# Home transfers signalled in smaller pieces, the second layer's routing of part two in fewer blocks, retention's reload ten blocks later

## The chip, the cores and the metric

The kernel runs on one core of one Trainium2 chip. The metric is the device time of one execution in microseconds. A core has five engines that run their own instruction streams and meet at semaphores: TensorE (PE; its weight loads are shown as PEld), VectorE (DVE), ScalarE (ACT), GpSimd (POOL) and SyncE (SP), which here only issues DMAs. "SPq" and "ACTq" are DMAs issued from SP and ACT.

## The reference, cut to what matters

`x` is 32 x 256 tokens of 128 features. Four layers follow one another, each added to `x` after a layer norm; the second and the fourth are the same mixture of experts with the same weights.

```
x = x + linear_attention(layernorm(x))
x = x + moe(layernorm(x))          # experts0
x = x + retention(layernorm(x))
x = x + moe(layernorm(x))          # experts1

def moe(x):                        # 8192 tokens, 8 experts, 128 -> 512 -> 128
    logits  = (x @ wg_red.T) @ wg_unit.T
    gates   = softmax(logits);  e = argmax(gates);  score = max(gates)
    for each expert e: out += (e chosen) * (gelu(x @ w1[e] + b1[e]) @ w2[e] + b2[e])
    return out * score
```

Only the chosen expert of a token is needed, so the kernel sorts the tokens by expert and computes each token once.

## The kernel before, in words

**Tiles.** The tokens are 64 tiles of 128 rows, held in `row` in on-chip memory (128 features, 8 gate columns, mean, 1/std, score, token number). For a mixture layer they are sorted by expert into 78 blocks of 128 places in DRAM (`xdisp`). Sorting is done in two parts, each with its own blocks: in the first mixture layer 32 and 32 tiles (blocks 0 to 38 and 39 to 77), in the second 24 and 40 tiles (blocks 0 to 30 and 31 to 77; `SPLIT` is the first block of part two).

**Routing (class `Route`).** For a part, DVE computes the logits and the shifted logits (`logits`, L319 to L322) and the one-hot choice (`choose`, L328 to L332); ACT takes the exponentials (`exponentials`, L298) and DVE the scores from them (L345, L346); PE counts the one-hots in two products (`counts`, L304, L305), DVE copies them (`take_counts`, L337, L339), makes running sums (`running`, L353 to L364), the place of every token (`places`, L371 to L375) and the table that says which expert a block belongs to (`block_map`). Every DVE step waits for the one before it. Then POOL sends each tile's rows to their places, one indirect DMA a tile (`scatter`, L291). Part one is routed during the layer before; part two is routed inside the blocks of its own layer, between DVE's block work, at blocks 3, 4, 5, 6, 7 and 9 (`routing`), with the exponentials on ACT in block 3 and the counts on PE in block 5.

**A block (function `experts`).** SP loads the block's rows into `xb`, a ring of 8 (L1103), so it waits until block j - 8 is finished before it issues block j; at `SPLIT` it also waits until part two is scattered. DVE normalises (L1232), PE transposes (L1132), DVE copies (L1239), PE multiplies with the first weights (L1140, 8 matmul records), ACT takes the gelu (L1189), PE multiplies with the second weights (L1150, 8 records), DVE adds the bias (L1244), scales and adds the row (L1255) and in the first mixture layer takes statistics (L1261). ACT loads the weights of block j + 3 (L1198, 258 KB). In iteration j PE does the transpose of j + 1, the hidden product of j and the result of j - 2; DVE finishes j - 2.

**Home.** POOL sends finished blocks back to their tokens' rows with one indirect DMA a block (`finished`, L1118): in the first mixture layer to `xres` in DRAM, in the second to the output. It begins with this only after the 32 or 40 scatters of part two. Finished rows wait in `yo`, a ring of 42 blocks (47 in the second mixture layer). The home DMAs count on a few semaphores: in the first mixture layer blocks 0 to 19, 20 to 38 and 39 to 77 have one each (`back["cuts"]`). When the ring comes round (`reused`), DVE waits until a whole such piece is home, at block 42 for blocks 0 to 19 and at block 62 for 20 to 38.

**Retention's first steps inside the first mixture layer.** Retention works on batches b of two tiles. Its first steps are put between the last blocks of experts0: after block j each engine calls `early(left)` with `left` = 78 - j. SP waits for the home transfers of blocks 0 to 38 (`rows_home`, L1322) and reloads `row` from `xres` in pieces of eight tiles, 568 KB each (`load_rows`, L1328). POOL takes the root for the first eight tiles (`row_root`, L1455 to L1466), DVE normalises (`normalised`, L1841), PE transposes and projects (L1543, L1552), ACT copies, DVE rotates (`turn`, `rotate`, `running_sum`), and a product operand is split into three bf16 parts: ACT `high` (L1750), POOL `rest_of` (L1470) and `weigh` (L1476), ACT `middle` (L1756), POOL `low` (L1482). The orders within each engine are written out by hand. After the last block SP stacks batch 0 (L1401, L1406), waits until all 78 blocks are home, issues two more row loads, and stacks batch 1, which PE needs for that batch's scores (L1585).

## Time and profile before

| | us |
|---|---|
| median of three runs (lowest, highest) | 1368.19 (1364.23, 1372.37) |
| the profiled execution's own time | 1365.57 |
| its span, first to last instruction | 1363.8 |
| PE, DVE, ACT, POOL busy | 1136.5, 1035.8, 891.0, 811.1 |
| first mixture layer's blocks, first transpose to last statistics | 608.3 to 801.5 |
| second mixture layer's blocks, first transpose to last home issue | 1171.7 to 1357.1 |

The profile is of one execution. Its page has the busy time by engine, the span in 40 slices, and the chain of work that ended last. Busy time in one stage says little about another, so the stage in question is read in the views of waits and in the timeline, where each group of instructions has its start, its length and what ended the idle time ahead of it.

### The profile page before, as it was taken

The page shows a single profiled execution, that of the slowest core. Times are in us where ns is not written, and L with a number is a line of the kernel's source. Part 1 is how long each engine was busy: PE and PEld are TensorE (multiplying, and loading weights), DVE is VectorE, ACT ScalarE, POOL GpSimd, SP SyncE. Part 2 cuts the span into 40 slices and gives each one's busy share as a digit, 9 for nine tenths or more (in the row PEclk, how much of TensorE's full clock was granted, in tenths as well). Part 3 has the DMA queues.
Part 4 walks back from the last instruction along what each step waited for, and adds up shares of the span by engine and source line. Part 5 has one row for each costly group of instructions (what it writes and reads, how often), then busy time and mean ns, then how long its engine had stood idle before and what let it go on. Part 6 is the DMA issues. An engine that isn't in the chain of part 4 may idle for free.

```text
span 1363.8 us, 36087 instructions
## 1 busy us (share of the span) xinstructions
PE 1136.5 (83%) x10747; PEld 863.6 (63%) x10747; DVE 1035.8 (76%) x2745; ACT 891.0 (65%) x2091; POOL 811.1 (59%) x1161
## 2 busy tenths in 40 slices
PE   2877777777777888878996978999999998786997
PEld 2444444444444555447996866777777776686996
DVE  1999999999999989886674756778788675463664
ACT  2999999999968989865553443554545444343553
POOL 6444545454536666302777546788877887457775
PEclk8899999999979999789998998999989898798998
DMA  4998743334434324614767555334334343254663
GB/s 100 230 224 242 173 69 69 69 69 69 70 48 88 81 64 87 134 38 156 233 223 218 170 150 145 111 111 121 113 105 113 111 113 97 91 185 160 215 222 123
DMA packets 183511, 177.58 MB, mean 130 GB/s; under 512 B 24940, under 2 KB 150153, under 8 KB 182993
## 3 DMA queue, kind: packets, MB, share of 16 engines
q1 hardware_dynamic: 151680, 116.37, 35.5%
q10 hardware_dynamic: 22608, 41.29, 8.7%
q0 software_dynamic: 9088, 18.25, 4.5%
q8 instruction: 69, 1.13, 0.4%
q14 instruction: 66, 0.53, 0.1%
HBM read 79.69 MB, written 56.84 MB: 100 GB/s over the span
## 4 chain that ended last, share of the span: by engine, by line
PE 42%; issue 14%; POOL 13%; ACT 12%; DVE 10%; DMA 3%; SPq 2%; DVEq 1%; ACTq 1%; POOLq 0%
PE bank L1140 10%; PE bank L1150 9%; ACT a_ex L884 6%; POOL xdisp L291 3%; ACT a_neg L877 3%; DVE a_qphi L966 3%; PE bank L702 3%; PE bank L1552 2%; PE bank L740 2%; PE bank L1653 2%; POOL r_fac L1486 2%; PE bank L1132 1%; PE bank L1604 1%; DVE a_kphi L966 1%; PE bank L1628 1%
## 5 line engine op out<-in xcount | busy, mean ns | idle before, releaser
L884 ACT ACTIVATE a_ex<-a_neg 128x512 f32<-128x512 f32 x512 | 306.2, 629 | 2.2 <-DVE a_neg L952 2.1
L1189 ACT ACTIVATE f_hT<-bank,wc 128x128 f32<-128x128 f32 x624 | 177.8, 368 | 166.0 <-PE bank L1140 144.7
L877 ACT ACTIVATE a_neg<-bank 128x512 f32<-128x512 f32 x288 | 172.8, 600 | 55.3 <-PE bank L702 42.4
L602 POOL TENSOR_TENSOR a_rest<-a_qk,a_parts 128x512 f32<-128x512 f32 x32 | 37.2, 1161 | 239.3 <-ACT a_parts L853 239.3
L1140 PE MATMUL bank<-f_xT,wc 128*128 128x128 f32 x1248 | 172.5, 283 | 7.1 <-DMA wc<-w1b 2.2
L966 DVE SCALAR_TENSOR_TENSOR a_kphi<-bank,a_ex 128x512 f32<-128x512 f32 x256 | 169.1, 681 | 8.2 <-ACT a_ex L884 5.5
L966 DVE SCALAR_TENSOR_TENSOR a_qphi<-bank,a_ex 128x512 f32<-128x512 f32 x256 | 171.3, 680 | 2.0 <-ACT a_ex L884 1.9
L291 POOL DMA_INDIRECT xdisp<-row,posi x128 | 126.1, 985 | 78.0 <-DVE posi L375 42.3
L1150 PE MATMUL bank<-w2s,f_hT 128*128 x1248 | 171.7, 281 | 0.7 <-issue 0.4
L952 DVE TENSOR_SCALAR a_neg<-bank 128x512 f32<-128x512 f32 x224 | 153.0, 683 | 25.0 <-PE bank L702 20.3
L702 PE MATMUL bank<-a_pstk,a_stk 96*128 96x256 bf16 x512 | 100.7, 292 | 81.1 <-DVE a_qphi L966 48.5
L1140 PEld LDWEIGHTS bank<-f_xT,wc 128*128 128x128 f32 x1248 | 158.7, 199 | 10.1 <-issue 7.1
L1150 PEld LDWEIGHTS bank<-w2s,f_hT 128*128 128x128 f32 x1248 | 155.1, 192 | 2.6 <-issue 1.7
L1244 DVE TENSOR_TENSOR yb<-bank,b2bc 128x136 f32<-128x136 f32 (+1 forms) x156 | 46.1, 295 | 115.7 <-PE bank L1150 110.5
L702 PEld LDWEIGHTS bank<-a_pstk,a_stk 96*128 96x128 bf16 x512 | 39.6, 101 | 132.5 <-DVE a_qphi L966 50.4
L1486 POOL TENSOR_TENSOR r_fac<-r_ms,mhalf 128x16 f32<-128x16 f32 x32 | 93.5, 2920 | 29.1 <-DVE r_ms L1878 29.0
L705 PE MATMUL bank<-a_stk,a_pstk 96*128 96x256 bf16 x512 | 93.2, 278 | 10.5 <-DVE a_qphi L966 8.7
L1118 POOL DMA_INDIRECT xres<-yo,oi x78 | 77.1, 988 | 37.0 <-DVE yo L1261 19.3
L1118 POOL DMA_INDIRECT out<-yo,oi x78 | 76.9, 986 | 26.2 <-issue 21.1
L740 PE MATMUL bank<-a_qphi,a_kvS 128*32 128x256 f32 x1024 | 87.1, 416 | 0.0
L1738 ACT COPY r_v<-bank 128x512 f32<-128x512 f32 x32 | 18.7, 586 | 102.3 <-PE bank L1572 102.3
L717 PE MATMUL bank<-a_kphi,a_v 128*32 128x128 f32 x2048 | 83.7, 283 | 0.0
(210 smaller groups left out, 2610.4 us busy)
## 6 DMA issues: line engine op xcount, KB each, us to landing
wc<-w1b ACTq DMA_DIRECT2D x156, 258.0 KB
a_stk<-a_bounce SPq DMA_DIRECT2D x192, 128.0 KB, 4.6
r_stk<-r_bounce SPq DMA_DIRECT2D x384, 64.0 KB
a_bounce<-a_parts SPq DMA_DIRECT2D x32, 384.0 KB, 2.3
r_bounce<-r_parts SPq DMA_DIRECT2D x96, 128.0 KB, 2.3
xdisp<-zrow SPq DMA_DIRECT2D x26, 429.0 KB, 7.9
xb<-xdisp SPq DMA_DIRECT2D x156, 71.5 KB
row<-xres SPq DMA_DIRECT2D x8, 568.0 KB, 4.9
```

The lines of the kernel that those rows point to most:

```text
L291: pool.indirect_dma_start(self.moe["xdisp"][self.layer], bass.IndirectOffsetOnAxis(ap=self.moe["posi"][:, i:i + 1], axis=0), self.buf["row ...
L702: last = nc.tensor.matmul(dst, stk[:, p, pair, 1, t * P:(t + 1) * P], pstk[:, 2 * pair:2 * pair + 2, :], start=True, stop=True)
L740: last = nc.tensor.matmul(AT_BANK[CT * r:CT * (r + 1), g * 256:(g + 1) * 256], kvS[:, 4 * k + r, :], qphi[:, 2 * k + r // 2, r % 2 * 256:( ...
L877: nc.scalar.activation(neg[:, s % 4, :], RING[s % 4][:], ACT.Relu, scale=-1.0).then_inc(neg_act, 1)
L884: nc.scalar.activation(ex[:, s % 4, :], neg[:, s % 4, :], ACT.Exp, scale=-1.0 if s % 2 == 0 or s == 9 else 1.0).then_inc(expd, 1)
L952: nc.vector.tensor_scalar_min(neg[:, s % 4, :], RING[s % 4][:], 0.0).then_inc(neg_dve, 1)
L966: nc.vector.scalar_tensor_tensor(dst, RING[s % 4][:], 0.0, ex[:, s % 4, :], ALU.max, ALU.add).then_inc(phi, 1)
L1118: pool.indirect_dma_start(back["rows"], bass.IndirectOffsetOnAxis(ap=oi[:, at:at + 1], axis=0), yo[:, at, :], None, bounds_check=NT * P - ...
L1140: last = nc.tensor.matmul(h_bank[j % 2][:, k * P:(k + 1) * P], wc[:, j % WB, k * P:(k + 1) * P], xT[:, j % 3, :], start=True, stop=True)
L1150: last = nc.tensor.matmul(y_bank[j % 2][:, None, 0:width], hT[:, j % HB, k * P:(k + 1) * P], moe["w2s"][:, ds(e * HC + k, 1), 0:width], st ...
L1189: nc.scalar.activation(hT[:, j % HB, k * P:(k + 1) * P], h_bank[j % 2][:, k * P:(k + 1) * P], ACT.Gelu, bias=wc[:, j % WB, HID + k:HID + k ...
L1486: nc.gpsimd.tensor_tensor(fac[:], ms[:], buf["mhalf"][:, 0:TPB * RH], ALU.pow).then_inc(root, 1)
```

## The change

Three edits and their consequences. (1) The home transfers of blocks 0 to 19 of the first mixture layer get two semaphores, 0 to 9 and 10 to 19. (2) In the second mixture layer the routing steps of part two stand at blocks 2, 3, 3, 3, 4 and 6 instead of 3, 4, 5, 6, 7 and 9; the exponentials on ACT stand in block 2 and the counts on PE in block 3. The first mixture layer keeps its places. (3) Retention's reload waits until 15 blocks are left instead of 25, with one piece after each of four blocks in a row instead of every other block; the other early steps of all engines are moved with it, POOL's first root four blocks ahead (32 blocks left instead of 28), and the `middle` step of batch 1 is moved behind the last block on ACT.

```diff
-        back = dict(rows=xres, cuts=(20, 39), out=[sem(f"rows_out{i}") for i in range(3)], ...
+        back = dict(rows=xres, cuts=(10, 20, 39), out=[sem(f"rows_out{i}") for i in range(4)], ...
@@ experts
+    STEPS = (3, 4, 5, 6, 7, 9) if const else (2, 3, 3, 3, 4, 6)
@@ experts, tensor
-                if j == BASE + 5:
+                if j == BASE + STEPS[2]:
                     route.counts(pe, 1, TOTALS, RANKS)
@@ experts, scalar
-                if j == BASE + 3:
+                if j == BASE + STEPS[0]:
                     route.exponentials(act, 1)
@@ experts, vector: routing(i)
-            if i == 3:
+            if i == STEPS[0]:
                 route.logits(dve, 1)
                 route.choose(dve, 1)
-            if i == 4:
+            if i == STEPS[1]:
                 route.scores(dve, 1)
-            if i == 5:
+            if i == STEPS[2]:
                 route.take_counts(dve, 1, TOTALS, RANKS)
-            if i == 6:
+            if i == STEPS[3]:
                 route.running(dve, 1)
-            if i == 7:
+            if i == STEPS[4]:
                 route.places(dve, 1)
-            if i == 9:
+            if i == STEPS[5]:
                 route.block_map(dve, 1)
@@ retention, sync: early(left)
-            if left == 25:
+            if left == 15:
                 rows_home(sp, before, back, 0)
-            if left in (25, 23, 21, 19):
-                g = (25 - left) // 2
-                load_rows(sp, buf, back, g, min(g, 1))
+            if 12 <= left <= 15:
+                load_rows(sp, buf, back, 15 - left, min(15 - left, 1))
@@ retention, gpsimd: early(left)
-            if left == 28:
+            if left == 32:
                 row_root(0)
-            if left == 15:
+            if left == 16:
                 rest_of(0)
                 weigh(0, 0)
-            if left == 13:
+            if left == 14:
                 low(0)
-            if left == 7:
+            if left == 5:
                 rest_of(1)
                 weigh(1, 1)
-            if left == 5:
+            if left == 1:
                 low(1)
@@ retention, tensor: early(left), the values of left
-   norm_transposes(0) 18, project(0) 16 and 14, norm_transposes(1) 13, project(1) 11 and 9, norm_transposes(2) 6
+   norm_transposes(0) 15, project(0) 13 and 11, norm_transposes(1) 9, project(1) 8 and 5, norm_transposes(2) 4
@@ retention, scalar: early(left), the values of left
-   copy_xnT(0) 18, copy_xnT(1) 13, high(0) 12, middle(0) 10, high(1) 4, middle(1) 2
+   copy_xnT(0) 15, high(0) and copy_xnT(1) 9, middle(0) 8, high(1) 3, middle(1) at the start of main
@@ retention, vector: early(left), the values of left
-   normalised(0) 21, normalised(1) 17, turn(0, 0) 16, turn(0, 1) and rotate(0) 14, normalised(2) 12, turn(1, 0) 11, turn(1, 1) and rotate(1) 9
+   normalised(0) 17, normalised(1) 14, turn(0, 0) 13, turn(0, 1) and rotate(0) 11, normalised(2) 8, turn(1, 0) 7, turn(1, 1) and rotate(1) 5
```

## Rows read from the trace of the kernel before

**Rows 1.** The page: shares of the chain that ended last, by engine.
```profile
PE 42%; issue 14%; POOL 13%; ACT 12%; DVE 10%; DMA 3%; SPq 2%; DVEq 1%; ACTq 1%; POOLq 0%
```

**Rows 2.** Waits, 606 to 820 us: us in total, times, longest.
```profile
DVE f_xn L1232 <- DMA xb<-xdisp: 10.9, 1, 10.9
```

**Rows 3.** Waits of SP's queue, 700 to 760 us.
```profile
SPq L1322 <- DMA xres<-yo,oi: 11.8, 1, 11.8
```

**Rows 4.** Waits, 1185 to 1364 us.
```profile
DVE f_xn L1232 <- DMA xb<-xdisp: 12.3, 1, 12.3
```

**Rows 5.** The home transfers: ns min/median/max, first and last start in us.
```profile
L1118 POOL DMA_INDIRECT xres<-yo,oi x78: 966/983/1121, 680.4 to 803.2; - x78
L1118 POOL DMA_INDIRECT out<-yo,oi x78: 980/983/1084, 1254.3 to 1356.1; - x78
```

**Rows 6.** Timeline, 715 to 755 us: start, length, engine, line, [idle before, releaser].
```profile
725.25 0.28 DVE L1261 BATCH_NORM_STATS2 yo<-yo 128x6 f32<-128x128 f32 x1
...
731.79 0.38 SPq L1328 DMA_DIRECT2D row<-xres  x1
...
737.61 1.91 PE L1140 MATMUL bank<-f_xT,wc 128*128 128x128 f32 x8
...
743.36 1.06 PE L1140 MATMUL bank<-f_xT,wc 128*128 128x128 f32 x8
...
746.02 0.37 POOL L1455 TENSOR_TENSOR g_both<-row 128x16 f32<-128x16 f32 x1
...
747.99 1.80 POOL L1466 TENSOR_TENSOR row<-g_var,mhalf 128x8 f32<-128x8 f32 x1
...
751.16 1.13 PE L1140 MATMUL bank<-f_xT,wc 128*128 128x128 f32 x8 [1.49 <-issue]
```

**Rows 7.** The row loads (L1328), eight in all.
```profile
DMA to landing us min/median/max: 3.9/4.9/5.7
```

**Rows 8.** Two stretches: us, busy us (x) of five engines, clock, DMA share, GB/s.
```profile
695.00:719.00 24.00, 24.00 (x209) 23.84 (x209) 16.15 (x72) 14.12 (x51) 18.43 (x19) 1.00 0.71 222
...
737.00:747.00 10.00, 9.66 (x67) 9.66 (x68) 5.39 (x25) 4.03 (x15) 7.70 (x12) 0.77 0.91 257
```

**Rows 9.** Timeline of POOL, retention's pieces for batch 0.
```profile
774.38 1.18 POOL L1470 TENSOR_TENSOR r_rest<-r_qk,r_parts 128x512 f32<-128x512 f32 x1
775.49 0.86 POOL L1476 TENSOR_TENSOR r_prod<-r_qk,zrow 128x256 f32<-128x256 f32 x1
...
779.10 1.18 POOL L1482 TENSOR_TENSOR r_parts<-r_rest,r_parts 128x512 bf16<-128x512 f32 x1
```

**Rows 10.** Timeline, the end of the first mixture layer (DVE, SP, PE).
```profile
801.22 0.29 DVE L1261 BATCH_NORM_STATS2 yo<-yo 128x6 f32<-128x128 f32 x1
...
805.33 1.01 SPq L1328 DMA_DIRECT2D row<-xres  x2
...
821.60 0.61 PE L1585 MATMUL bank<-r_stk 96*128 96x256 bf16 x2 [7.54 <-DMA r_stk<-r_bounce]
```

**Rows 11.** Timeline of the second mixture layer's routing (DVE, then POOL).
```profile
1183.25 0.35 DVE L1255 SCALAR_TENSOR_TENSOR yo<-yb,xb 128x128 f32<-128x128 f32 x1
...
1185.42 0.48 DVE L319 TENSOR_TENSOR t<-row 128x320 f32<-128x320 f32 x1
...
1188.03 0.49 DVE L332 TENSOR_TENSOR oh<-t,m 128x320 f32<-128x320 f32 x1
...
1193.84 0.29 DVE L1244 TENSOR_TENSOR yb<-bank,b2bc 128x128 f32<-128x128 f32 x1 [2.77 <-PE bank L1150]
...
1194.44 0.48 DVE L337 COPY t<-bank 128x320 f32<-128x320 f32 x1
...
1196.34 0.82 DVE L353 TENSOR_TENSOR_SCAN upto<-ones,t 128x320 f32<-128x320 f32 x1
...
1200.44 0.78 DVE L371 TENSOR_TENSOR rank<-rank,upto 128x320 f32<-128x320 f32 x1
...
1203.29 1.12 POOL L291 DMA_INDIRECT xdisp<-row,posi  x1 [24.18 <-DVE posi L375]
```

More of the change, by code:

```diff
@@ L97, in build @@
         route1 = Route(nc, buf, moe, route_sems, 1, 24)
-        back = dict(rows=xres, cuts=(20, 39), out=[sem(f"rows_out{i}") for i in range(3)], loaded=[sem(f"rows_in{i}") for i in range(3)])
+        back = dict(rows=xres, cuts=(10, 20, 39), out=[sem(f"rows_out{i}") for i in range(4)], loaded=[sem(f"rows_in{i}") for i in range(3)])
         final = dict(rows=out.rearrange("p t d -> (p t) d"), cuts=(31,), out=[sem(f"final_out{i}") for i in range(2)])
@@ L1687, in early @@
         def early(left):
-            if left == 18:
+            if left == 15:
                 pe.wait_ge(flow["const"], 16 * len(const))
                 norm_transposes(0, 0)
-            if left == 16:
+            if left == 13:
                 project(0, 0, 0)
-            if left == 14:
+            if left == 11:
                 project(0, 0, 1)
-            if left == 13:
+            if left == 9:
                 norm_transposes(1, 1)
-            if left == 11:
+            if left == 8:
                 project(1, 1, 0)
-            if left == 9:
+            if left == 5:
                 project(1, 1, 1)
-            if left == 6:
+            if left == 4:
                 norm_transposes(2, 0)
@@ L1804, in early @@
         def early(left):
-            if left == 18:
+            if left == 15:
                 copy_xnT(0, 0)
-            if left == 13:
+            if left == 9:
+                high(0, 0)
                 copy_xnT(1, 1)
-            if left == 12:
-                high(0, 0)
-            if left == 10:
+            if left == 8:
                 middle(0)
-            if left == 4:
+            if left == 3:
                 high(1, 1)
-            if left == 2:
-                middle(1)
         def main(begin):
+            middle(1)
             copy_v(0, 0)
@@ L1939, in early @@
         def early(left):
-            if left == 21:
+            if left == 17:
                 dve.wait_ge(bulk["zero"][1], 16 * ZCHUNKS)
                 normalised(0)
-            if left == 17:
+            if left == 14:
                 normalised(1)
-            if left == 16:
+            if left == 13:
                 turn(0, 0)
-            if left == 14:
+            if left == 11:
                 turn(0, 1)
@@ L1950, in early @@
                 running_sum(0)
-            if left == 12:
+            if left == 8:
                 normalised(2)
-            if left == 11:
+            if left == 7:
                 turn(1, 0)
-            if left == 9:
+            if left == 5:
                 turn(1, 1)
```

## The prediction

> **What bounds the kernel now.** I read the chain by engine first: PE holds 42% of it, POOL, ACT and DVE 10 to 13% each [rows 1]. No engine bounds the whole, so a single stall in one stage is worth its full length where every engine stands still for it. The waits of the two mixture stages show one such stall each: DVE waits 10.9 us for a block's rows in the first [rows 2] and 12.3 us in the second [rows 4]. Both times the block ring is empty because SP, which loads it, is held.
>
> In the first, SP stands 11.8 us on the home transfers of blocks 0 to 38 (L1322) before it may reload rows for retention [rows 3]. POOL began the home transfers at 680.4 and needs 803.2 - 680.4 = 122.8 us for 77 steps, 1.29 us each while it never waits [rows 5]; block 38 starts at 680.4 + 38 x 1.29 = 729.4 and lands 2.1 us later (the last one starts at 803.2, and SP passes its wait for it at 805.33 [rows 5, 10]). The reload starts at 731.79 [rows 6].
>
> In the second, block 31 waits for the last of 40 scatters. POOL starts them at 1203.29, after 24.18 us of waiting for the places of part two [rows 11], and starts the first home transfer right behind them, at 1254.3 [rows 5]: 51.0 us for 40, 1.27 each. From there its 78 home transfers run to 1356.1, at 101.8/77 = 1.32 us, nearly without a pause, to the end of the kernel. So in this stage both the block chain (through the stall) and POOL's chain hang on the time at which the places are known.
>
> **Part 1, home transfers in pieces of 10 and 10.** DVE waits at block 42 for block 9 instead of block 19. DVE takes statistics of block 48 at 725.25 [rows 6]; at 209/17 = 12.3 blocks in 24 us, 1.95 us a block (17 PE records each) [rows 8], block 42 stands at 713.5. Block 19 is home at 680.4 + 24.5 + 2.1 = 707.0. The wait is over 6 us before it is asked for, so a finer signal gives 0. Below, it adds one semaphore wait of DVE at block 52; block 19 is long home then. Part 1: 0, between -0.1 and +0.1.
>
> **Part 2, routing of the second layer.** DVE can start the logits behind block 78 + 0 instead of 78 + 1: 1183.25 + 0.35, thus 1183.6 instead of 1185.42, 1.8 us earlier [rows 11]. Now the sum of what follows, in the new order, all from [rows 11]:
> - logits and choice: 1185.42 to 1188.03 + 0.49 = 3.1 us, to 1186.7.
> - PE's counts now stand ahead of the next hidden product and result, and both wait for the choice. Before, from the choice (1188.52) to the bias behind the counts (1193.84) it was 5.3 us, of which 0.5 was PE waiting for a normalised block that is there in the new order. So 4.8 us, to 1191.5, and 0.6 for bias and finish (1193.84 to 1194.44), to 1192.1.
> - scores: 1.0 us (two DVE steps of 0.5, hidden in the gap before, not shown in a row; I take the size of the neighbouring steps); copies of the counts 1.0 (two of 0.48); running sums from 1196.34 to about 1198.7, 2.4 us. To 1196.5.
> - the ordinary work of one block, 1200.44 - 1196.34 - 2.4 = 1.7 us, of which 0.5 was a wait: 1.2 to 1.7. To 1198.0.
> - places: 1200.44 to 1203.29, less POOL's start, 2.6 us. To 1200.6, and POOL at 1200.9.
> The old chain had four blocks of ordinary work in it, the new one two, but with PE's counts fully exposed. POOL starts the scatters 1203.29 - 1200.9 = 2.4 us earlier; with the other reading of the one-block term 2.9. I take 2.7. The ends: 0 if the exponentials on ACT (between two gelus, each change of function costs a table load, and DVE's scores wait for them) or PE's counts take the whole advance; 5 if PE's counts overlap the ordinary work as before. What it costs PE (about 4 us of idle in blocks 2 to 4) is covered by the stall at block 31, which is 12.3 us [rows 4]; without that cover it would come off. The stall shrinks by the same 2.7, all later blocks and all home transfers move by it. DVE's ring wait at block 47 is for blocks 0 to 30, and both sides of it move together: nothing new there.
>
> **Part 3, the reload ten blocks later.** What goes: the wait of 10.9 us [rows 2]; the slow restart behind it, since at 737.61 eight products take 1.91 us and at 743.36 1.06 [rows 6], the granted clock being 0.77 of full over these 10 us against 1.00 in the steady stretch [rows 8], which is 0.23 x 10 = 2.3 us; and the 1.5 us that PE stood at 749.7 for nothing that the profile shows, while the fourth reload was moving [rows 6]. Sum 14.7 us. The last statistics, at 801.22 [rows 10], would stand at 786.5 if nothing new were waited for. The early pieces of PE, ACT and DVE are the same in number, so their own time stays.
>
> What comes, step by step. Block 55's statistics: 725.25 + 7 x 1.95 = 738.9. SP issues block 63's rows at 739.3 and the first reload at 739.7 (block 38 is home since 731.5, so that wait is nothing). It lands 4.9 us later [rows 7], at 744.6. POOL's root now stands behind block 46's home transfer, which ends at 680.4 + 46 x 1.29 + 1.0 = 740.7. **So a new wait appears: POOL stands 3.9 us for the reload**, and behind it in POOL's queue are 31 home transfers. The root takes 746.02 to 749.79, 3.8 us [rows 6] (it only moves from block 50). It ends at 748.4.
> DVE normalises the first retention batch after finishing block 59, at 725.25 + 10 x 1.95 + 1 = 745.8 and waits until 748.4: 2.6 us, and PE, which is one block ahead, loses about 2.5 of them.
> Four reloads now go out in four blocks. In the steady stretch the DMA engines are 0.71 busy at 222 GB/s; at 257 GB/s they are 0.91 busy [rows 8], so 568 KB is 568/(257/0.91) = 2.0 us of all engines; four make 8.0 us, and four blocks leave 0.29 x 4 x 1.95 = 2.3 free. 5.7 us of transfers pile up. The rings take part of that (weights are asked for three blocks, 5.9 us, ahead), and PE's 2.5 us stand takes part, since nothing new is asked for then. How much, no row shows: I take 1 us of extra stall, nearer to the lower end as a single reload beside running blocks cost PE at most the 1.49 us above, between 0 and 5.7. DVE and PE then end at 786.5 + 2.5 + 1 = 790.0.
> POOL: home transfer of block 47 at 748.6; 30 more at 1.29, 38.7; rest and weigh twice, low once before the last: 2 x 2.04 + 1.18 = 5.3, with overlap 5.0 [rows 9]. The last one starts at 792.3. Its waits for ACT's high and middle parts have passed by then or cost less than 1 us, since POOL is late, not ACT: POOL reaches `rest_of(0)` at 748.6 + 15 x 1.29 = 768, and ACT makes the high part in iteration 69, in which DVE takes block 66's statistics: 725.25 + 18 x 1.95 = 760.4, and 3.5 of new stall and up to 3 of the early pieces' own work on top, 764 to 767.
> **So the new bound of the stage is POOL, 2 us behind DVE.** It matters because of what hangs on the last home transfer: SP waits for it, issues two row loads (805.33) and only then stacks batch 1, for which PE waits 7.54 us, until 821.60 [rows 10]. That is 18.4 us behind the last home transfer's start, and SP's steps there are unchanged. Retention moves by 803.2 - 792.3 = 10.9 us. `low(1)` and `middle(1)` come behind the last block now, but at 794 and 788, while SP asks for the low part some 8 us after the home wait: no cost. I take 10.9. Bounds: 7.2 if the whole pile of DMA shows on PE (786.5 + 2.5 + 5.7 + 1.1 for the last home transfer = 795.8, less 803.2); 13.5 if POOL does not wait and PE's side decides.
>
> By the Trainium skill ("DMA: Bandwidth & Descriptors", section "Issuing engines are not separate DMA queues"), DMAs started by the scalar, sync or gpsimd engine all run on the same 16 DMA engines and interleave. This speaks against four reloads in a row, as weights (ACT), block rows (SP) and home transfers (POOL) then all slow down; the trace agrees so far as the share goes from 0.71 to 0.91 with two reloads in 10 us. It is the mechanism of the second rival below, which is reckoned from rows.
>
> **Sum.** 0 + 2.7 + 10.9 = 13.6 us. The profiled execution took 1365.57, so 1352.0; the median of the three runs is 2.6 above it, and the forecast as a median is 1368.2 - 13.6 = 1354.6 us. A change of 0.5% (6.8 us) is about what a measurement can tell from none.
>
> **Rivals**, each as a median:
> 1. The four reloads bind: the pile of 5.7 us goes fully into the block chain. 7.2 + 2.7 = 9.9 us, 1358.3. For it: PE's unexplained stop of 1.49 us beside a single reload [rows 6]. Against: the slack of the rings.
> 2. The second layer gains nothing, since packing exposes the counts and the exponentials: 10.9 us, 1357.3. For it: each step waits for another engine. Against: 1.8 us of the advance is just the earlier start.
> 3. POOL is not late (the reload lands sooner or homes run faster) and the routing's counts overlap: 13.5 + 4 = 17.5 us, 1350.7.
> 4. **Slower.** The 31 home transfers behind POOL's new wait run beside the reloads and slow down. Each us per transfer is 31 us, for nothing else in the stage hides POOL once it is last. The whole gain of 13.6 is used up at 13.6/31 = 0.44, that is from 1.73 us a transfer on; at 1.9 it is 5.3 us slower, 1373.5. For it: POOL's queue is 15 blocks behind at its worst and no cover is left. Against: in 737 to 747 with a share of 0.91 the transfers before kept their 1.29.
> 5. The change doesn't do what it says: SP is still held at block 63, because the home transfers of blocks 0 to 38 are not signalled earlier. Then the stall only moves, and 2.7 us are left, 1365.5. Against: 731.5 against 739.7.
>
> **Chances.** Forecast 0.54, rival 1 0.18, rival 2 0.10, rival 3 0.09, rival 4 0.04, rival 5 0.05. All but the last two are faster by over 6.8 us, though the lower edge of rival 1 touches it: faster 0.88, same 0.08, slower 0.04. The range reaches from rival 3 to rival 1 with 2 to 3 us for the scatter of the runs (the three before span 8 us): 1349.5 to 1361.0.
>
> **What would show it.** In the profile after: no wait of SP in L1322 for the first piece and no DVE wait for rows of about 11 us near 726; clock 1.00 there; POOL idle 3 to 4 us ahead of L1455 at about 744; last home start near 792, PE's L1585 of batch 1 near 811. In the second layer POOL's first scatter of part two 2.7 us nearer to the layer's first transpose, and the wait for block 31's rows 9 to 10 us instead of 12.3. It would be wrong if PE shows new stops of several us in blocks 63 to 70 with DMA share near 1, if POOL's home transfers take over 1.5 us each, or if the distance from the last home start to L1585 is not 18.4 us.

## The result, and the profile after

The changed kernel takes 1358.55 us (median of 20 runs, 1348.06 to 1368.81); the kernel before, 1368.86 (20 runs, 1360.89 to 1375.09). The ratio is 0.9925, 95% interval 0.9907 to 0.9942: 10.3 us faster, between 7.9 and 12.7. The forecast was 13.6 us faster and 1354.6 us, with a range of 1349.5 to 1361.0: the time lies in the range, and the gain is smaller than forecast by more than the interval allows. A second series of the same kernel (e12 below) gave a ratio of 0.9901 (0.9866 to 0.9936), 13.6 us. The profiled execution took 1353.54 us with a span of 1351.7, against 1365.57 and 1363.8.

Single executions of the same kernel differ by up to 21 us, which is more than the change. So the stages are compared by the distance between two instructions of one trace. New line numbers are one higher in `experts` (L1103 is L1104, L1118 is L1119, L1132 is L1133, L1140 is L1141, L1261 is L1262, L1328 is L1329).

**First mixture layer.** The waits of SP's queue between 700 and 765 us hold no line of L1322 any more, where 11.8 us stood [rows 3]:
```profile
SPq L1104 <- DVE yo L1262: 43.7, 24, 3.9
```
The waits between 741 and 776 us (us in total, times, longest) name what came in its place; against [rows 2] there is no wait of DVE for a block's rows:
```profile
POOL g_both L1455 <- DMA row<-xres: 5.0, 1, 5.0
...
DVE xn L1839 <- POOL row L1466: 3.6, 1, 3.6
PE bank L1133 <- DVE f_xn L1233: 3.5, 2, 2.8
```
These three are one chain: the reload holds POOL's root, the root holds DVE's first retention batch, and DVE's next block holds PE. The timeline shows it, with the last home transfer and the end of the stage below it (to be read against [rows 6, 10]):
```profile
741.51 0.41 SPq L1329 DMA_DIRECT2D row<-xres  x1
...
747.91 0.22 POOL L1455 TENSOR_TENSOR g_both<-row 128x16 f32<-128x16 f32 x1 [5.00 <-DMA row<-xres]
...
749.73 1.68 POOL L1466 TENSOR_TENSOR row<-g_var,mhalf 128x8 f32<-128x8 f32 x1
751.51 0.60 DVE L1839 TENSOR_SCALAR xn<-row 128x128 f32<-128x128 f32 x2 [3.59 <-POOL row L1466]
752.76 0.33 PE L1133 MATMUL bank<-ident,f_xn 128*128 128x128 f32 x1 [2.79 <-DVE f_xn L1233]
...
788.52 0.97 POOL L1119 DMA_INDIRECT xres<-yo,oi  x1 [1.40 <-DVE yo L1262]
790.45 0.97 POOL L1119 DMA_INDIRECT xres<-yo,oi  x1 [0.96 <-DVE yo L1262]
...
794.64 0.29 DVE L1262 BATCH_NORM_STATS2 yo<-yo 128x6 f32<-128x128 f32 x1
...
797.40 0.98 POOL L1119 DMA_INDIRECT xres<-yo,oi  x1 [0.30 <-issue]
799.53 1.01 SPq L1329 DMA_DIRECT2D row<-xres  x2
...
814.31 0.39 PE L1585 MATMUL bank<-r_stk 96*128 96x256 bf16 x2 [2.58 <-DMA r_stk<-r_bounce]
```
At 788.52 and 790.45 (blocks 72 and 73) POOL waits for DVE again: it has caught up. The first reload was issued at 741.51 and let POOL go at 747.91, 6.4 us later, where the prediction took 4.9. PE's wait for batch 1's stack is 2.58 us instead of 7.54. Two stretches of the same trace (us; busy us of PE, PEld, DVE, ACT, POOL; granted clock, DMA share, GB/s; columns as in [rows 8]):
```profile
741.00:753.00 12.00, 8.22 (x65) 7.41 (x64) 5.68 (x28) 4.57 (x16) 5.73 (x12) 1.00 0.97 279
753.00:760.00 7.00, 7.00 (x49) 7.00 (x49) 3.44 (x17) 2.89 (x10) 5.48 (x6) 0.76 0.73 227
```
With four reloads in a row the DMA engines are 0.97 busy, and behind PE's stop the granted clock is 0.76 for 7 us. In e3, e8 and e12, which have the same code here, the DMA share ahead of the same stop is as high (0.95 to 1.01 over 7 us), but the slow clock behind it is not there. These are the 7 us behind the stop (2.94, 2.04 and 2.07 us long) in e3, e12 and e9:
```profile
752.43:759.43 7.00, 7.00 (x58) 6.85 (x59) 5.30 (x24) 3.80 (x13) 5.25 (x6) 1.00 0.89 274
747.20:754.20 7.00, 7.00 (x58) 6.85 (x59) 4.76 (x20) 3.79 (x13) 5.24 (x6) 1.00 0.99 303
751.20:758.20 7.00, 7.00 (x47) 7.00 (x48) 3.42 (x17) 2.66 (x9) 5.24 (x6) 0.76 0.38 116
```

**Second mixture layer.** The waits between 1170 and 1352 us, against 12.3 us [rows 4] and 24.18 us [rows 11]:
```profile
POOL xdisp L291 <- DVE posi L375: 20.1, 1, 20.1
...
DVE f_xn L1233 <- DMA xb<-xdisp: 7.1, 1, 7.1
```
The routing's chain, as [rows 11]:
```profile
1173.77 0.48 DVE L319 TENSOR_TENSOR t<-row 128x320 f32<-128x320 f32 x1
...
1176.92 1.13 PE L304 MATMUL bank<-oh,ones 128*128 128x320 f32 x2 [3.80 <-DVE oh L332]
...
1181.86 0.29 DVE L1245 TENSOR_TENSOR yb<-bank,b2bc 128x128 f32<-128x128 f32 x1 [4.54 <-PE bank L1151]
...
1183.41 0.49 DVE L337 COPY t<-bank 128x320 f32<-128x320 f32 x1
...
1184.22 0.81 DVE L353 TENSOR_TENSOR_SCAN upto<-ones,t 128x320 f32<-128x320 f32 x1
...
1188.07 0.77 DVE L371 TENSOR_TENSOR rank<-rank,upto 128x320 f32<-128x320 f32 x1
...
1190.92 1.12 POOL L291 DMA_INDIRECT xdisp<-row,posi  x1 [20.10 <-DVE posi L375]
```
From the logits to the first scatter it is 17.2 us, before 17.9. These two traces ran the start of the layer at different granted clocks, though, and at the same clock the chain did not get shorter (the table of clocks below). The exposed part shows: PE stands 3.80 us for the choice, then DVE 4.54 us for PE.

### The profile page after: what moved, and what is told of

It reads as the page before. It is cut to its first block, busy times and chain, and to the rows that moved or that the text cites. A ratio compares the mean times of both kernels' runs of the same rounds, so it can differ in the third digit from the quotient of the medians.

```text
span 1351.7 us, 36088 instructions
## 1 busy us (share of the span) xinstructions
PE 1145.1 (85%) x10747; PEld 866.1 (64%) x10747; DVE 1036.8 (77%) x2745; ACT 891.6 (66%) x2091; POOL 812.9 (60%) x1161
## 4 chain that ended last, share of the span: by engine, by line
PE 33%; POOL 28%; issue 25%; DVE 5%; ACT 4%; DMA 2%; SPq 1%; DVEq 0%; POOLq 0%; ACTq 0%
PE bank L1141 8%; PE bank L1151 8%; POOL xdisp L291 5%; POOL a_rest L602 3%; POOL a_parts L608 2%; POOL r_fac L1486 2%; PE bank L1552 2%; PE bank L1653 2%; POOL rstd L427 2%; POOL row L615 1%; POOL a_parts L606 1%; PE bank L1604 1%; POOL xn L439 1%; POOL row L284 1%; SPq L1407 1%
## 5 line engine op out<-in xcount | busy, mean ns | idle before, releaser
L1141 PE MATMUL bank<-f_xT,wc 128*128 128x128 f32 x1248 | 172.4, 283 | 5.4 <-DMA wc<-w1b 2.2
L1141 PEld LDWEIGHTS bank<-f_xT,wc 128*128 128x128 f32 x1248 | 158.4, 199 | 8.2 <-issue 5.4
L1119 POOL DMA_INDIRECT xres<-yo,oi x78 | 78.0, 1001 | 25.0 <-issue 20.5
L1119 POOL DMA_INDIRECT out<-yo,oi x78 | 77.0, 987 | 26.5 <-issue 21.5
```

The source lines that it names most:

```text
L1119: pool.indirect_dma_start(back["rows"], bass.IndirectOffsetOnAxis(ap=oi[:, at:at + 1], axis=0), yo[:, at, :], None, bounds_check=NT * P - ...
L1141: last = nc.tensor.matmul(h_bank[j % 2][:, k * P:(k + 1) * P], wc[:, j % WB, k * P:(k + 1) * P], xT[:, j % 3, :], start=True, stop=True)
```

## The experiments

The table has the distances from the traces. A to D count from the first mixture layer's first transpose: A home transfer of block 47, B last statistics of DVE, C last home transfer, D scores of batch 1, E scores of batch 9. F and G count from the second mixture layer's first transpose: F first scatter of part two, G first transpose of block 31. "Device" is the ratio to the kernel before in the same series.

| kernel | A | B | C | D | E | F | G | device (95%) |
|---|---|---|---|---|---|---|---|---|
| before | 132.9 | 193.0 | 194.9 | 213.3 | 298.7 | 31.6 | 85.9 | |
| changed | 141.5 | 184.6 | 187.3 | 204.2 | 288.1 | 27.5 | 81.7 | 0.9925 (0.9907 to 0.9942) |
| e1, cuts alone | 132.9 | 192.4 | 194.4 | 212.4 | 297.3 | 28.7 | 83.2 | 1.0008 (0.998 to 1.0036) |
| e2, routing alone | 132.7 | 192.8 | 194.7 | 213.1 | 297.9 | 27.0 | 81.1 | 0.9969 (0.994 to 0.9999) |
| e3, reload alone | 141.2 | 183.5 | 186.3 | 204.0 | 289.2 | 31.7 | 86.0 | 0.9919 (0.9888 to 0.995) |
| e4, reloads every other block | 140.4 | 182.7 | 185.5 | 203.5 | 292.9 | 29.8 | 85.0 | 0.9944 (0.9912 to 0.9975) |
| e5, reload at 19 left | 136.5 | 184.2 | 186.9 | 203.7 | 288.1 | 26.8 | 81.2 | 0.9918 (0.9883 to 0.9952) |
| e6, stack first | 139.0 | 181.8 | 184.5 | 194.4 | 286.2 | 29.7 | 85.1 | 0.9933 (0.99 to 0.9967) |
| e7, root at 27 left | 130.5 | 183.0 | 185.8 | 202.9 | 287.0 | 27.5 | 81.8 | 0.9941 (0.9903 to 0.9978) |
| e8, routing looser | 141.8 | 184.1 | 186.8 | 203.7 | 288.0 | 24.9 | 79.5 | 0.9902 (0.9867 to 0.9936) |
| e9, one piece | 141.7 | 184.8 | 187.5 | 204.3 | 292.7 | 29.8 | 85.7 | 0.995 (0.9911 to 0.9988) |
| e10, e5 spread and e8 | 136.6 | 181.7 | 184.4 | 202.5 | 288.4 | 27.2 | 82.6 | 0.9905 (0.9873 to 0.9937) |
| e11, e10 and e6 | 136.8 | 182.9 | 185.7 | 195.6 | 287.8 | 26.9 | 81.3 | 0.9891 (0.9857 to 0.9925) |
| e12, changed again | 140.7 | 183.3 | 186.0 | 203.2 | 289.4 | 26.9 | 82.7 | 0.9901 (0.9866 to 0.9936) |

Four traces have the changed kernel's first mixture layer and the order behind it unaltered (changed, e3, e8, e12): B lies from 183.3 to 184.6, C from 186.0 to 187.3, D from 203.2 to 204.2. e6's edit begins behind the last block, so its B and C are those of the same code too, and they are 181.8 and 184.5, in a trace whose home transfers start 2.6 us sooner from the beginning. Three have the layer of before (before, e1, e2; e1's finer cuts move nothing there): D from 212.4 to 213.3. That is how far one code's numbers scatter.

**The clock at the start of the second layer.** F and G scatter by up to 3 us between traces with the same places of the routing. The granted clock sorts them. These are the first 9.5 us of the layer, ahead of the first step that the edit moves, in the kernel before, e1, the changed kernel, e4 and e12:
```profile
1171.74:1181.24 9.50, 7.87 (x35) 7.49 (x36) 3.21 (x13) 3.83 (x10) 4.49 (x9) 0.50 0.30 114
1177.22:1186.72 9.50, 7.87 (x45) 7.45 (x46) 3.21 (x13) 4.04 (x11) 4.49 (x9) 0.64 0.31 114
1163.43:1172.93 9.50, 7.87 (x45) 7.40 (x45) 3.21 (x13) 4.39 (x13) 4.52 (x9) 0.64 0.31 114
1168.77:1178.27 9.50, 7.87 (x35) 7.49 (x36) 3.20 (x13) 3.83 (x10) 4.48 (x9) 0.50 0.31 114
1162.93:1172.43 9.50, 7.26 (x46) 6.22 (x45) 3.50 (x15) 5.39 (x15) 4.50 (x9) 0.87 0.38 141
```
A clock of 0.50 is the lower of its two levels (1.2 of 2.4 GHz) all the time, the others are mixtures of both. All 14 traces by that clock, in us from the layer's first transpose. "Chain" is the time from the logits (L319) to the first scatter. The old places of the routing are blocks 3, 4, 5, 6, 7, 9, the packed ones 2, 3, 3, 3, 4, 6, the looser ones (e8) 2, 3, 4, 4, 5, 7:

| clock, places | traces | logits | chain | F | G | last home transfer |
|---|---|---|---|---|---|---|
| 0.50, old | before, e3 | 13.7, 13.8 | 17.9, 17.9 | 31.6, 31.7 | 85.9, 86.0 | 184.4, 187.6 |
| 0.50, packed | e4, e6, e9 | 11.7, 11.7, 11.7 | 18.1, 18.0, 18.1 | 29.8, 29.7, 29.8 | 85.0, 85.1, 85.7 | 184.4, 186.9, 184.3 |
| 0.50, looser | e11 | 11.9 | 15.1 | 26.9 | 81.3 | 183.3 |
| 0.64, old | e1 | 12.3 | 16.4 | 28.7 | 83.2 | 180.7 |
| 0.64, packed | changed, e7 | 10.3, 10.4 | 17.2, 17.2 | 27.5, 27.5 | 81.7, 81.8 | 180.6, 180.8 |
| 0.64, looser | e10 | 10.4 | 16.7 | 27.2 | 82.6 | 184.8 |
| 0.86 to 0.87, packed | e2, e5, e12 | 9.8, 9.7, 9.8 | 17.1, 17.1, 17.1 | 27.0, 26.8, 26.9 | 81.1, 81.2, 82.7 | 179.9, 180.0, 185.3 |
| 0.87, looser | e8 | 9.8 | 15.1 | 24.9 | 79.5 | 182.4 |

At the same clock the packed places bring the logits 2.0 us sooner and make the chain 0.1 to 0.8 us longer, so F gains 1.2 (at 0.64) to 1.9 (at 0.50), and G 0.2 to 1.5. At the last home transfer nothing of it is left: 184.4 in the kernel before and 184.4 and 184.3 in e4 and e9; 180.7 in e1 and 180.6 and 180.8 in the changed kernel and e7. Only between e3 and e6, which both have a longer end, are there 0.7 us. The timeline of POOL shows what holds the end, in the kernel before and in the changed one (block 72 in both):
```profile
1347.95 0.98 POOL L1118 DMA_INDIRECT out<-yo,oi  x1 [0.92 <-DVE yo L1255]
...
1335.86 0.98 POOL L1119 DMA_INDIRECT out<-yo,oi  x1 [0.91 <-DVE yo L1256]
```
POOL has caught up with the blocks by then and waits for DVE; in all 14 traces this transfer starts 0.8 us behind DVE's work on its block. So the last home transfers follow the block chain and no longer the first scatter. The groups are small and were formed after the fact. The longer end of e3, e6 and e12 (3 to 5 us more than others in their group) goes with no edit.

**e1, the cuts alone.**
```diff
-        back = dict(rows=xres, cuts=(20, 39), ...
+        back = dict(rows=xres, cuts=(10, 20, 39), ...
```


> The kernel before with edit 1 alone (home transfers of blocks 0 to 19 on two semaphores). My theory: the signal for block 19 is there 6 us before DVE asks, so nothing moves: ratio 1.000 within 0.003, SP's 11.8 us wait stays. Rival (the finer signal frees the ring earlier): 1 to 2 us faster.


The ratio is 1.0008, within 0.3 to 0.4% either way, and SP's wait (queue waits, 700 to 765 us) is still there:
```profile
SPq L1322 <- DMA xres<-yo,oi: 10.4, 1, 10.4
```
As expected: the finer signal moves nothing by itself.

**e2, the routing alone**: the kernel before with the STEPS line of the diff and the five places that read it.

> The kernel before with edit 2 alone (second layer's routing of part two at blocks 2, 3, 3, 3, 4, 6). The changed kernel's profile has POOL's first scatter of part two 27.5 us behind the layer's first transpose, against 31.6 before. Theory: this edit alone gives all of that, 3.5 to 4 us of device time, since block 31 and POOL's home transfers both hang on it; wait for block 31's rows 7 to 8 us instead of 12.3. Rival (PE's exposed counts give it back): under 1.5 us.


The wait for block 31's rows (waits, 1160 to 1300 us) shrank, by a little more than the expected 7 to 8 us left:
```profile
DVE f_xn L1233 <- DMA xb<-xdisp: 6.5, 1, 6.5
```
The device time fell by 0.31%, 4.2 us, from next to nothing to 8.2, so the rival of under 1.5 us is not ruled out. The 4.1 us between F of the two profiles shown are not the edit's alone: e1, with the old places, has F at 28.7. Plain means over all traces (old places 30.7, packed 28.1) say 2.5, but mix the clocks; at the same clock it is 1.2 to 1.9, and nothing at the end of the layer.

**e3, the reload and the early steps alone**: the changed kernel with the old cuts and the old places of the routing.

> The kernel before with edit 3 alone (reload and all early steps later). Theory: batch 1's scores (L1585) come 9 us nearer to the first mixture layer's first transpose, as in the changed kernel, and the device time falls by 8 to 10 us, since retention's rounds behind it are unchanged. Together with the edit of the routing it adds up to the whole change (about 12 in profiles). Rival (the two edits share one slack, or retention gives part of it back): under 6 us.


D at 204.0 and a ratio of 0.9919, 11.1 us (6.8 to 15.3), where 8 to 10 were expected. The whole change has 0.9925 and 0.9901, so within the intervals this edit is all of the gain, and what the routing adds to it can't be told. The rival of under 6 us is out.

**e4, the reloads every other block.**
```diff
-            if 12 <= left <= 15:
-                load_rows(sp, buf, back, 15 - left, min(15 - left, 1))
+            if left in (15, 13, 11, 9):      # pieces 0, 1, 2, 3
+                load_rows(...)
```


> The changed kernel with the four reloads after blocks 63, 65, 67, 69 (15, 13, 11, 9 left) instead of four blocks in a row. Theory (POOL's chain of home transfers behind its wait for the first reload bounds the stage): the first piece lands about 1 us sooner, the last home transfer and L1585 move by 0 to 1.5 us, DVE's last statistics by 2 to 4. Rival (the pile of transfers bounds it): L1585 moves by 3 us or more and the time falls by as much.


D moved by 0.7 us, B by 1.9, which is no more than one code's scatter. The ratio, 0.9944, is not better than the changed kernel's, and E is 292.9, 3.5 to 4.9 us later than in the four traces above: the scores of batch 4 come 13.3 us behind those of batch 3, in the changed kernel 10.1. So the late pieces seem to be paid for in retention; what makes batch 4 wait was not looked into. The rival, that the pile of transfers bounds D, found no support; e9 asks it more sharply.

**e9, one piece only** (the other three are issued behind batch 0's stack).
```diff
+            if left == 15:
+                load_rows(sp, buf, back, 0, 0)
...
             stack(0, 0, 1)
+            for g in (1, 2, 3):
+                load_rows(sp, buf, back, g, 1)
             rows_home(sp, before, back, 1)
```


> The changed kernel with only the first reload (8 tiles) behind block 63; the other three are issued after batch 0 is stacked. Times from the first mixture layer's first transpose. Theory (the three further pieces cost the block chain what the prediction called the pile): the DMA share around the reload falls from 0.97 to 0.8, DVE's last statistics come 2 to 3 us sooner than 184.6, and the last home transfer with them, as POOL has caught up with DVE by block 72. Rival (the block chain's extra time is the root's wait and the early steps packed into 15 blocks): under 1 us.


The same two stretches as in the changed kernel:
```profile
741.00:753.00 12.00, 8.94 (x72) 8.34 (x71) 6.18 (x28) 5.04 (x19) 5.37 (x11) 0.98 0.64 194
753.00:760.00 7.00, 7.00 (x48) 6.85 (x47) 3.87 (x18) 3.27 (x12) 5.48 (x6) 0.80 0.51 163
```
The DMA share fell from 0.97 to 0.64, and B did not move (184.8), nor did the slow clock behind the stop. My theory fell: while POOL and DVE wait for the first piece, the other three cost the blocks nothing that shows. Put at the seam they do cost: E is 292.7, 3 to 5 us later than in the changed kernel.

**e5, the reload at 19 to 16 blocks left.**
```diff
-            if left == 15:
+            if left == 19:
                 rows_home(sp, before, back, 0)
-            if 12 <= left <= 15:
-                load_rows(sp, buf, back, 15 - left, min(15 - left, 1))
+            if left in (19, 18, 17, 16):     # pieces 0, 1, 2, 3
+                load_rows(...)
```


> The changed kernel with the reload at 19, 18, 17, 16 blocks left instead of 15 to 12; all else, POOL's root at 32 left too, as in the changed kernel. Times from the layer's first transpose. Theory (POOL's 5.0 us and DVE's 3.6 us wait for the first piece are the price of the late reload): both waits go, home transfer 47 at 136 to 137 instead of 141.5, DVE's last statistics at 181 instead of 184.6, last home transfer 183 to 184 instead of 187.3, batch 1's scores 200 to 201 instead of 204.2; device time 3 to 4 us below the changed kernel. Rival (the home transfers of blocks 0 to 38 are not back yet and SP is held again): a wait of SP of over 1 us and a DVE wait for rows, no gain.


A came at 136.5 as expected, and both waits for the reload are gone. But B and C did not move (184.2, 186.9), and the ratio, 0.9918, is that of the changed kernel within its interval, not 3 to 4 us below it. The waits of 728 to 800 us name two successors: POOL stands 4.9 us ahead of `rest_of`, which by the program waits for ACT's high part (the profile names DVE's statistics here, and ACT for the same wait in e7), and DVE waits 1.0 us for a block's rows:
```profile
POOL r_rest L1470 <- DVE yo L1262: 4.9, 1, 4.9
...
DVE f_xn L1233 <- DMA xb<-xdisp: 1.0, 1, 1.0
```
In 737 to 750 us of this trace the DMA share is 1.01 and PE's clock 0.87:
```profile
737.00:750.00 13.00, 11.23 (x79) 10.86 (x80) 6.45 (x30) 4.65 (x17) 10.40 (x16) 0.87 1.01 317
```
So here, where nobody waits for the reload, the blocks are disturbed: DVE's wait for rows is followed by a stop of PE of 1.89 us at 738.77. That the four in a row did it is likely, not shown. SP's waits show no L1322: the rival is out.

**e7, the root at 27 blocks left.**
```diff
-            if left == 32:
+            if left == 27:
                 row_root(0)
```


> The changed kernel with POOL's first root at 27 blocks left instead of 32. Theory that POOL's chain alone bounds the stage: its 5.0 us wait goes, home transfer 47 at 133, last one 182 to 183, batch 1's scores at 200. Theory that DVE and PE are close behind: DVE waits about 2 us longer for the root (5.5 instead of 3.6), its last statistics come at 186 to 187 instead of 184.6, the last home transfer at 187 to 189 and the scores do not move by more than 1 us.


The waits of 728 to 800 us:
```profile
POOL r_rest L1470 <- ACT r_parts L1750: 4.9, 1, 4.9
...
DVE xn L1839 <- POOL row L1466: 3.3, 1, 3.3
...
POOL g_both L1455 <- DMA row<-xres: 1.1, 1, 1.1
```
POOL's 5.0 us for the reload became 1.1, and 4.9 us for ACT's high part came up later: POOL had only been late enough not to notice it. POOL started 2.6 us sooner in this trace by itself (block 46 at 129.2 against 131.9), so A's 130.5 is 8.4 sooner by the edit. C, at 185.8, lies within the scatter of the unchanged code (184.5 to 187.3). POOL's chain alone does not bound the stage. The cost that I expected on DVE did not come: it waits 3.3 us for the root, not 5.5, and B is 183.0, not 186 to 187.

**e6, batch 1 stacked first.**
```diff
             stack(0, 0, 1)
+            stack(1, 1, 1)
             rows_home(sp, before, back, 1)
             load_rows(sp, buf, back, 4, 2)
             load_rows(sp, buf, back, 5, 2)
-            stack(1, 1, 1)
             load_rows(sp, buf, back, 6, 2)
```


> The changed kernel with SP stacking batch 1 before it waits for the home transfers of blocks 39 to 77 (then the four reloads). Prediction's claim: batch 1's scores hang on the last home transfer, 17 to 18 us behind it, so with the order turned they come free of it. PE waits only 2.6 us there now, so this gives at most 2.6 us: scores at 201.6 instead of 204.2. If the claim is wrong (the restack's own length or the low part of POOL bounds it) the scores stay at 204 or come later.


The scores of batch 1 came at 194.4, 9.9 us behind the last home transfer instead of 16.9. So they did hang on it, by more than I allowed: PE's 2.6 us of wait did not count the batch 0 work that now goes on beside it. The timeline of PE shows the rest:
```profile
819.96 0.61 PE L1585 MATMUL bank<-r_stk 96*128 96x256 bf16 x2 [6.86 <-DMA r_stk<-r_bounce]
```
That is batch 2, whose stack is now behind the home wait and four reloads. By batch 9 E is 286.2, but C was 1.5 to 2.8 us sooner in this trace already; counted from C it is 101.7, against 100.8 to 103.4 in the four traces above. Nothing of the lead is left, the device time is unchanged within its interval. The wait moved by one batch.

**e8, the routing looser.**
```diff
-    STEPS = (3, 4, 5, 6, 7, 9) if const else (2, 3, 3, 3, 4, 6)
+    STEPS = (3, 4, 5, 6, 7, 9) if const else (2, 3, 4, 4, 5, 7)
```


> The changed kernel with part two's routing in the second layer at blocks 2, 3, 4, 4, 5, 7: PE's counts, DVE's copies and running sums one block later. In the changed kernel DVE stands 4.5 us for PE, whose counts hold up the result it needs. Theory (the order, not the number of blocks, sets the chain): the scores move into that gap, the first scatter comes 0 to 1.2 us sooner than 27.5 behind the layer's first transpose. Rival (each block of distance costs its ordinary work, 1.9 us): 29.4.


F at 24.9, the lowest of all; e10 and e11, with the same places, have 27.2 and 26.9. At the same clock (0.50, 0.64, 0.87) the chain is 2.9, 0.5 and 2.0 us shorter than with the packed places. One block more in it made it shorter: the counts no longer stand ahead of the result that DVE needs, and its wait for PE there is 1.29 us instead of 4.44 (e8 against e12). The last home transfer does not show it (182.4 to 184.8, packed 179.9 to 186.9), and the device ratio (0.9902) does not tell it from the changed kernel.

**e10 and e11, put together.** Reloads at 19, 17, 15, 13 left and the looser routing; e11 adds e6's order.

> The changed kernel with the reloads at 19, 17, 15, 13 left and part two's routing at 2, 3, 4, 4, 5, 7. Turning the root's wait away (e5) moved the pile onto the blocks, spreading it (e4) kept the wait; both together should give DVE's last statistics at 181 to 182 instead of 184.6 and retention 2 us sooner, and the second layer 1 to 2 us: 2 to 5 us below the changed kernel. Rival (the packed early steps bound the blocks, and POOL's wait for ACT's high part bounds POOL): last home transfer stays at 186 to 187, and at most the second layer's part is gained.

> e10 and SP stacking batch 1 ahead of the wait for all home transfers. In e6 the stack came 10 us sooner but PE then waited 6.9 us for batch 2, and by batch 9 retention was 1.9 us ahead of the changed kernel. Theory: the same 1 to 2 us on top of e10, so 4 to 7 us below the changed kernel. Rival: given back wholly by the reloads that now stand ahead of batch 2's stack, equal to e10.


B is 181.7 and 182.9, within or just below the 181.8 to 184.6 of the changed layer's code. As e6's 181.8 comes with its early start, a gain of some 1 us may be there, but two traces can't show it. The device ratios, 0.9905 and 0.9891, overlap the 0.9901 of the changed kernel in the same series: 0.5 us slower to 1.4 us faster by the middle values, against the 2 to 7 expected. e11 has the lowest median (1354.82 us, the changed kernel beside it 1356.52), but a difference of 1.7 us is within what these runs can't tell.

**e12, the changed kernel again.**

> The changed kernel once more, on the same chip as the last three, for a second profile. Batch 1's scores 204 +- 1 us behind the first mixture layer's first transpose, first scatter of the second layer's part two 26.5 to 30 behind its first transpose, device time 8 to 13 us below before. If the second layer's 27.5 was a lucky start, this one is nearer to the 28.7 that the kernel before showed in e1.


13.6 us faster than before (8.8 to 18.3), just above the expected 8 to 13; D 203.2, F 26.9. F is lower than the first profile's, and the table of clocks says why: the start ran at 0.87, not 0.64.

## Why the prediction was right

**The bound.** Right for the first mixture layer. Its stall went as said and gave the gain: D from 212.9 (mean of three) to 203.8 (mean of four), 9.1 us, kept through retention (E 298.0 to 288.7, 9.3 us) and up to the second mixture layer (from one layer's first transpose to the next 565.8 to 555.5, 10.3 us). On the device this edit alone gives 11.1 (e3), the whole change 10.3 and 13.6. The second layer's stall shrank too, from 12.3 to 7.1 us (9 to 10 forecast), but in part because the blocks ahead of it come later: block 30's transpose is at 68.3 in e1 and at 72.9 in the changed kernel, at the same clock. That is the cost to PE of about 4 us that the prediction counted as covered. The layer got no shorter. So the total is in its range because the first part is near enough to its 10.9; of the 2.7 beside it nothing can be shown. That the second series has 13.6 to the digit is luck, its interval is 8.8 to 18.3.

**Part 1, nothing.** Right (e1).

**Part 2, 2.7 us.** The start was right: the logits come 2.0 us sooner at the same clock, 1.8 forecast. The chain behind them was to become 0.6 to 1.1 us shorter, and became 0.1 to 0.8 longer, with PE's counts in front of the result that DVE needs (4.4 to 5.5 us of DVE's wait in the packed traces, 1.3 to 2.8 in the old ones). So the places are known 1.2 to 1.9 us sooner. The step that failed is "**The stall shrinks by the same 2.7, all later blocks and all home transfers move by it**": G moves by 0.2 to 1.5 us, and the last home transfer by nothing that shows. The prediction had read POOL's home transfers as running "nearly without a pause, to the end of the kernel" from 101.8/77 = 1.32 us. But at 1.29 us a step POOL would have been done 2.5 us sooner, and these 2.5 us stand at the end, from block 71 on: POOL waits for the blocks, and the block chain ends the layer. Why the blocks do not keep their lead from G on is open. The 4.1 us between the two profiles shown would have flattered the prediction.

**Part 3, 10.9 us.** The mechanism was right step by step: the named new wait of POOL (3.9 predicted, 5.0 measured; 4.0 in e12), the one of DVE behind it (2.6; 3.6, in e12 2.3), POOL and DVE ending close together. What was too large is the gain, 9.1. The terms, from the layer's first transpose: last statistics predicted at 181.7, measured 183.3 to 184.6; last home transfer 184.0 against 186.0 to 187.3. The step that failed is "**So the new bound of the stage is POOL**". Its 2 us behind DVE are there (2.7), but POOL had caught up by block 72 (1.40 and 0.96 us of wait for DVE), so its last stretch hangs on DVE's block chain, and freeing POOL alone moved nothing (e5, e7). The block chain was longer than summed: from block 55's statistics to the last ones 47.7 us before and 53.9 after, 6.2 more, where the prediction had 3.5. Of the 6.2, 3.6 are DVE's wait for the root. 0.24 x 7 = 1.7 us are the slow clock behind PE's stop, a term that was left out; it is in this trace and in e9, and not in e3, e8 and e12, where the same distance is 53.1, 52.0 and 51.9. The other 0.9 is the early steps: blocks 63 to 77 take 1.9 us more than before with them packed in, and the blocks ahead 1.0 less. The 1 us for the pile of reloads does not show (e9).

The distance from the last home transfer to batch 1's scores, taken as unchanged at 18.4, was 16.9 to 17.7. SP's queue shows where the difference lies, in its nine stack issues for that batch (before, then after):
```profile
813.48 5.55 SPq L1406 DMA_DIRECT2D r_stk<-r_bounce  x9
...
807.64 4.25 SPq L1407 DMA_DIRECT2D r_stk<-r_bounce  x9
```
They begin 10.3 and 10.2 us behind the last home transfer, and before there is a pause of 1.3 us among them. All three traces of the old layer have such a pause (D - C 18.0 to 18.4), but so have e3, e4 and e10 (17.7 to 18.1), so it does not come from the change; what makes it is open.

Two smaller slips of the working: 122.8 us over 77 steps is 1.59 us a step, not 1.29. The 1.29 is POOL's pace where it does not wait, and that is how it was used. And the lower bound of part 3, from 795.8, is 7.4, not 7.2.

By the Trainium skill ("TensorE: Matmul & The Clock Gate", section "What's actually happening"), TensorE's default state is throttled and activity releases it. By that rule an idle stretch can be paid for twice. For the old stop the traces agree: behind 8.9 to 10.5 us of idle the clock is 0.66 to 0.70 over 7 us in before, e1 and e2. For the new one, of 1.7 to 2.9 us, they are divided: 0.76 in the changed kernel and e9, 1.00 in e3, e4, e7, e8 and e12. So a short stop can bring the restart with it, and a sum should have it as a chance, not as a certain cost.

**The rivals.** The pile of reloads (rival 1, which the prediction's paragraph on the DMA engines calls the second): the DMA share rose to 0.97 as reckoned, but no cost shows while the engines wait for the first piece (e9); in e5 DVE waits 1.0 us for rows beside the pile. Rival 2 (the second layer gains nothing) is not out: its exposed waits are there, 3.80 and 4.54 us, the first scatter gains, the end of the layer does not, and e2's device interval reaches from 0.1 to 8.2 us. Its 1357.3 is nearer to the measured 1358.55 than the forecast's 1354.6. Rival 1's 1358.3 is nearest of all, without its mechanism: that is luck. Rival 3 needed a POOL that is not late. Rival 4: home transfers kept their pace, the first ones behind the reload 1.3 us each. Rival 5 is out, L1322 is gone.

## What to carry to other kernels

A stall on which every engine stands is worth its length and its restart, less the waits that the repair creates; whether a short new wait brings a restart too differed here from trace to trace. When a chain over three engines is moved, removing one of its waits uncovers the next (the reload, then ACT's high part, then batch 2's stack), and none of these moved the end; before pressing on, compare where the two longest queues end. A lead at the start of a stage is worth something only if the queue that it leads also ends the stage. Where a step that one engine needs stands ahead of the result that another needs, one block of distance is shorter than none. And two traces are compared at the same granted clock, or their difference is not the edit's.

## What the runs showed that was not expected

The same code gives different stage lengths from run to run, and part of that has a name: with the packed places the first scatter of the second layer's part two came at 29.7 to 29.8, 27.5 or 26.8 to 27.0 us, as the first 9.5 us of the layer had a clock of 0.50, 0.64 or 0.87. The two profiles alone would have put the routing's gain at 4.1 us, where it is 1.2 to 1.9 at the same clock. The changed kernel's single times span 1348 to 1369 us. And three row loads of 568 KB, with the DMA engines at 0.97, cost running blocks nothing measurable while the engines waited for the first one anyway.
